# A token-level transformer layer: the set-up and the filling of the pipeline in another order

### What does this kernel compute?

```python
def _compute_levels(token_ids, num_levels):                # 32 levels
    is_open = (token_ids[..., None] == OPEN_TOKENS).any(-1)
    is_close = (token_ids[..., None] == CLOSE_TOKENS).any(-1)
    delta = is_open.astype(jnp.int32) - is_close.astype(jnp.int32)
    def step(lvl, d):
        lvl = jnp.clip(lvl + d, 0, num_levels - 1)
        return (lvl, lvl)
    ...
h = level_emb[levels] * 0.15                               # (8, 512, 256)

q, k, v = jnp.split(layernorm(h) @ w_attn, 3, axis=-1)     # 16 heads of 16
wei = jnp.einsum('bhqd,bhkd->bhqk', q, k) * hs ** (-0.5)
wei = softmax(jnp.where(causal, wei, -jnp.inf), axis=-1)
h = h + (wei @ v, heads joined) @ w_proj

def act_quant(x):
    scale = 127.0 / jnp.clip(jnp.max(jnp.abs(x), axis=-1, keepdims=True), 1e-05)
    return jnp.clip(jnp.round(x * scale), -128, 127) / scale
def weight_quant(w):
    scale = 1.0 / jnp.clip(jnp.mean(jnp.abs(w)), 1e-05)
    return jnp.clip(jnp.round(w * scale), -1, 1) / scale
g = bit_linear(layernorm(h), w1)                           # act_quant, weight_quant, 256 -> 1024
g = silu(depthwise_conv1d(g over tokens, conv_w, conv_b))  # three taps
h = h + bit_linear(g, w2)                                  # 1024 -> 256
```

### What does the change do?

In the set-up, the token test moves ahead of the embedding's statistics, the running sum ahead of `xhat`, and the products that spread level rows (`spread_group`) as well as the scores of the table ahead of v. ScalarE takes the pick matrices, `y_low`, the filling of `v_blk`, the first copy of the table's split and the first `onehot`. The split itself loses its last step, which is folded into the one before. Marks and counts of a group are two functions, and the counts of group 1 come later. In the filling, the three passes are written out: scores by columns of one batch alternate with scores by rows of the next, the values and projection of batch 0 come behind, and the rounding and clipping of the weights and the diagonals for the convolution are placed between them. TensorE gets filler products, `keep_warm(n)`, of ones by ones into a bank that is overwritten later. Four small scalings on VectorE become three-operand instructions. The loops behind `attend(0)` are the same but for these scalings.

```diff
         @block.tensor
         def _(pe):
 
+            def keep_warm(n):
+
+                row = ones[:, :].bitcast(BF16)
+                for _ in range(n):
+                    nc.tensor.matmul(bank[5][:, 0:2 * P], row[:, 0:P], row, start=True, stop=True)
+
+            pe.wait_ge(s["set_up"], 1)
+            keep_warm(14)
             pe.wait_ge(s["is_token"], 2)
             nc.tensor.matmul(bank[6][0:B, :], sign_bf[:, :], is_token[:, :], start=True, stop=True).then_inc(s["step_psum"], 1)
 
+            keep_warm(12)
             pe.wait_ge(s["cf_in"], 16)
             pe.wait_ge(s["emb_xhat"], 1)
...
             mm.then_inc(s["xhat_tp"], 1)
+            keep_warm(2)
...
             mm.then_inc(s["qk_psum"], 1)
...
+            def spread_group(g):
+
+                pick = group_pick[:, g * QH:(g + 1) * QH, :].rearrange("p b l -> p (b l)")
+                nc.tensor.matmul(bank[(4, 6)[g]][:, :], pick, level_rows[:, :],
+                                 start=True, stop=True).then_inc(s["group_psum"], 1)
+
+            pe.wait_ge(s["levels_ready"], 1)
+            pe.wait_ge(s["ident_ready"], 2)
+            pe.wait_ge(s["picks_ready"], 1)
+            for g in range(GROUPS):
+                spread_group(g)
+            keep_warm(2)
...
             mm.then_inc(s["s_psum"], 1)
...
+            for c in range(DC):
+                mm = nc.tensor.matmul(bank[2][:, 0:D], xhat_t[:, c, :], wa[:, c, 2 * D:3 * D],
+                                      start=(c == 0), stop=(c == DC - 1))
+            mm.then_inc(s["v_psum"], 1)
...
@@ -423,25 +438,45 @@
...
-            pe.wait_ge(s["levels_ready"], 1)
-            pe.wait_ge(s["ident_ready"], 2)
...
-                spread_group(g)
-            pe.wait_ge(s["low_ready"], 2)
-            pe.wait_ge(s["s_split"], 5)
...
-            attend(-3, 1)
+            keep_warm(2)
+            spread_levels(0)
+            keep_warm(5)
+            pe.wait_ge(s["low_ready"], 2)
+            pe.wait_ge(s["s_split"], 4)
+            for t in range(TT):
+                score_rows(0, t)
+                keep_warm(2)
             pe.wait_ge(s["wabs"], 2)
-            pe.wait_ge(s["set_up"], 1)
             nc.tensor.matmul(bank[7][:, 0:2], ones[:, :], wsum[:, :], start=True, stop=True).then_inc(s["wsum_psum"], 1)
-            attend(-2, 0)
-            pe.wait_ge(s["v_ready"], 2)
+            keep_warm(4)
...
+            spread_levels(1)
+            for half in range(2):
+                for c in (2 * half, 2 * half + 1):
...
+            keep_warm(6)
+            turn_max(1)
+            spread_levels(2)
+            for half in range(2):
+                for c in (2 * half, 2 * half + 1):
+                    score_cols(1, c)
+                for t in (2 * half, 2 * half + 1):
+                    score_rows(2, t)
+            pe.wait_ge(s["v_ready"], QH + 1)
+            for t in range(TT):
+                gather_values(0, 0, t)
+            turn_max(2)
+            turn_y(0, 0, 0)
+            turn_y(0, 0, 1)
             pe.wait_ge(s["wscaled"], 1)
-            pe.wait_ge(s["emb_split"], 5)
+            pe.wait_ge(s["emb_split"], 4)
             pe.wait_ge(s["wp_in"], 16)
-            attend(-1, 1)
+            project(0, 0)
+            project(0, 1)
             attend(0, 0)
             for i in range(1, B - 3):
                 attend(i, i % 2)
...
             nc.scalar.activation(head_rows[:, :], r2[0:2 * H, :], ACT.Copy).then_inc(s["low_ready"], 1)
+            act.wait_ge(s["ident_ready"], 1)
+            act.wait_ge(s["picks_set"], 2)
+            nc.scalar.activation(group_pick[:, :, :], ident_h[0:B, 0:B].unsqueeze(2).broadcast_to([B, B, L]),
+                                 ACT.Copy).then_inc(s["picks_ready"], 1)
+            columns = ident_h[:, :].rearrange("p (n l) -> p n l", l=L)
+            nc.scalar.activation(marks_pick[:, :, 0:3 * L].rearrange("p n (a l) -> p n a l", l=L),
+                                 columns.unsqueeze(2).broadcast_to([P, QH, 3, L]), ACT.Copy).then_inc(s["picks_ready"], 1)
+            nc.scalar.activation(absent_pick[:, :, 3 * L:P], columns, ACT.Copy).then_inc(s["picks_ready"], 1)
+            act.wait_ge(s["lev_chain"], 2)
+            nc.scalar.activation(y_low, c_sum, ACT.Copy, scale=-1.0).then_inc(s["low_levels"], 1)
+            nc.scalar.activation(counts_pick[:, :, :].rearrange("p n (a l) -> p n a l", l=L),
+                                 columns.unsqueeze(2).broadcast_to([P, QH, QH, L]), ACT.Copy).then_inc(s["picks_ready"], 1)
+            nc.scalar.activation(v_blk[:, :, QH * HD:], head4.unsqueeze(1).broadcast_to([P, SC, QH]),
+                                 ACT.Copy).then_inc(s["v_ready"], 1)
...
-            act.wait_ge(s["w2_in"], 16)
-            nc.scalar.activation(w2t[:, :, :].rearrange("p c d -> p (c d)"), w2_raw,
-                                 ACT.Abs, accum_out=wsum[:, 1:2]).then_inc(s["wabs"], 1)
+            act.wait_ge(s["s_psum"], 1)
+            nc.scalar.activation(t1[:, :], bank[3][:, :], ACT.Copy).then_inc(s["s_split"], 1)
+            act.wait_ge(s["level_psum"], 1)
+            nc.scalar.activation(onehot[:, 0, :], bank[0][:, :], ACT.Copy).then_inc(s["onehot_ready"], 1)
...
@@ -695,23 +751,27 @@
...
-            attend(-3, 1)
-
-            put_count(1, 1)
-            exponent(0, 0, 0)
-            exponent(0, 0, 1)
+            put_count(0, 0)
+            act.wait_ge(s["v_psum"], 1)
+            for j in range(QH):
+                nc.scalar.activation(v_blk[:, :, j * HD:(j + 1) * HD],
+                                     bank[2][:, 0:D].rearrange("p (c j d) -> p c j d", c=SC, d=HD)[:, :, j, :],
+                                     ACT.Copy, scale=head4[:, j:j + 1]).then_inc(s["v_ready"], 1)
+            act.wait_ge(s["w2_in"], 16)
+            nc.scalar.activation(w2t[:, :, :].rearrange("p c d -> p (c d)"), w2_raw,
+                                 ACT.Abs, accum_out=wsum[:, 1:2]).then_inc(s["wabs"], 1)
+            put_max(0)
+            attend(-2, 0)
+            put_count(2, 0)
+            for c in range(SC):
+                exponent(1, 1, c)
             round_weights(0, w1_raw)
-            exponent(0, 0, 2)
-            exponent(0, 0, 3)
             round_weights(1, w2_raw)
-            put_max(1)
-            attend(-1, 1)
+            put_max(2)
+            for u in range(2):
+                put_yt(0, u)
+            for u in range(2):
+                put_h1(0, u)
             attend(0, 0)
             for i in range(1, B - 3):
                 attend(i, i % 2)
...
+            nc.gpsimd.memset(y_row, 0.0).then_inc(s["lev_chain"], 1)
...
         def _(dve):
             V = nc.vector
             dve.wait_ge(s["cf_in"], 16)
+            V.tensor_copy(sign_bf[:, :], sign).then_inc(s["is_token"], 1)
+            dve.wait_ge(s["x_in"], 16)
+            V.tensor_scalar(is_token[:, :], ids[:, :], token, None, ALU.is_equal).then_inc(s["is_token"], 1)
             V.tensor_copy(ident_h[:, :], ident).then_inc(s["ident_ready"], 1)
-            V.tensor_copy(ident_bf[:, :], ident).then_inc(s["ident_ready"], 1)
-
             dve.wait_ge(s["emb_in"], 16)
             V.tensor_scalar(emb[:, :], emb[:, :], EMB_SCALE, None, ALU.mult).then_inc(s["emb_done"], 1)
             dve.wait_ge(s["emb_done"], 1)
@@ -1061,48 +1123,30 @@
             dve.wait_ge(s["emb_stat"], 2)
             V.tensor_scalar(emv[:, 2:3], emv[:, 1:2], LN_EPS, None, ALU.add).then_inc(s["emb_stat"], 1)
 
-
-            V.tensor_copy(sign_bf[:, :], sign).then_inc(s["is_token"], 1)
-            dve.wait_ge(s["x_in"], 16)
-            V.tensor_scalar(is_token[:, :], ids[:, :], token, None, ALU.is_equal).then_inc(s["is_token"], 1)
+            dve.wait_ge(s["step_psum"], 1)
+            dve.wait_ge(s["lev_chain"], 1)
+            V.tensor_tensor_scan(c_sum, bank[6][0:B, :], y_row, 0.0, ALU.add, ALU.add).then_inc(s["lev_chain"], 1)
             dve.wait_ge(s["emb_stat"], 4)
             V.tensor_scalar(xhat[:, :], emb[:, :], emv[:, 0:1], emv[:, 3:4], ALU.subtract,
                             ALU.mult).then_inc(s["emb_xhat"], 1)
-
-            V.memset(y_row, 0.0).then_inc(s["lev_chain"], 1)
-            dve.wait_ge(s["step_psum"], 1)
-            dve.wait_ge(s["lev_chain"], 1)
-            V.tensor_tensor_scan(c_sum, bank[6][0:B, :], y_row, 0.0, ALU.add, ALU.add).then_inc(s["lev_chain"], 1)
             dve.wait_ge(s["lev_chain"], 2)
-            V.tensor_scalar(y_low, c_sum, -1.0, None, ALU.mult).then_inc(s["lev_chain"], 1)
             V.tensor_scalar(y_high, c_sum, -1.0, float(L - 1), ALU.mult, ALU.add).then_inc(s["lev_chain"], 1)
+            dve.wait_ge(s["lev_chain"], 3)
+            dve.wait_ge(s["low_levels"], 1)
+            V.tensor_tensor_scan(y_row, y_low, y_high, 0.0, ALU.max, ALU.min).then_inc(s["lev_chain"], 1)
             dve.wait_ge(s["lev_chain"], 4)
-            V.tensor_tensor_scan(y_row, y_low, y_high, 0.0, ALU.max, ALU.min).then_inc(s["lev_chain"], 1)
-            dve.wait_ge(s["lev_chain"], 5)
```

(142 more changed lines are left out.)

### What does the profiler show before the change?

The page is one execution under the profiler, slowest core; times in us unless marked ns, Lnnn a source line. Parts: engine busy times, 40 slices in busy tenths (PEclk is TensorE's granted clock), DMA queues, the critical chain, the costliest instruction groups (busy, mean ns, idle before and its releaser), DMA issues.

```text
span 284.8 us, 4056 instructions
## 1 busy us (share of the span) xinstructions
PE 248.1 (87%) x1287; PEld 151.3 (53%) x1287; DVE 227.1 (80%) x397; ACT 208.5 (73%) x352; POOL 166.8 (59%) x155
## 2 busy tenths in 40 slices
PE   1936979999999999999999698989989898988483
PEld 0801165776677767666766435544635454454362
DVE  3777763397877777766589999999999999999963
ACT  3601732358777776889999999999998989899520
POOL 2000423335979797976858775977658383847713
PEclk9999999999999999999999979999999999999968
DMA  6700000000031230303000302121201002020224
GB/s 204 301 0 0 1 2 0 0 0 0 3 74 25 51 61 17 74 0 76 1 0 2 74 1 56 21 48 26 74 2 53 23 2 74 0 74 3 75 74 147
DMA packets 22214, 12.25 MB, mean 43 GB/s; under 512 B 17217, under 2 KB 21569, under 8 KB 21937
## 3 DMA queue, kind: packets, MB, share of 16 engines
q1 hardware_dynamic: 22192, 11.99, 15.4%
HBM read 3.60 MB, written 4.19 MB: 27 GB/s over the span
## 4 chain that ended last, share of the span: by engine, by line
PE 48%; ACT 26%; issue 11%; DVE 7%; POOL 3%; DMA 2%; SPq 1%; ACTq 1%; DVEq 0%; POOLq 0%
PE bank L372 10%; PE bank L395 7%; ACT pre L734 7%; ACT hid L755 5%; PE bank L358 4%; PE bank L357 4%; PE bank L337 3%; PE bank L467 3%; ACT o_copy L778 3%; PE bank L382 2%; POOL pre L990 2%; PE bank L510 2%; ACT r L725 2%; DMA wa<-in_w_attn 2%; ACT wa L725 2%
## 5 line engine op out<-in xcount | busy, mean ns | idle before, releaser
L467 PE MATMUL bank<-xs_t,w1t 128*128 128x512 f16 x256 | 63.2, 386 | 3.9 <-issue 2.4
L931 POOL TENSOR_TENSOR hid<-hid,count 128x1024 f32<-128x1024 f32 x16 | 37.5, 2357 | 39.3 <-ACT hid L633 39.2
L990 POOL TENSOR_TENSOR pre<-pre,wa 128x511 f32<-128x511 f32 x24 | 30.1, 1270 | 31.4 <-DVE pre L1267 31.4
L734 ACT ACTIVATE pre<-bank,cb,cws 128x512 f32<-128x512 f32 x56 | 43.4, 790 | 1.1
L1267 DVE SCALAR_TENSOR_TENSOR pre<-bank,cws,pre 128x511 f32<-128x511 f32 x56 | 40.3, 741 | 2.7 <-ACT pre L734 2.2
L467 PEld LDWEIGHTS bank<-xs_t,w1t 128*128 128x128 f16 x256 | 24.0, 100 | 34.2 <-issue 7.2
L372 PEld LDWEIGHTS bank<-v_blk,hid 128*128 128x128 f32 x256 | 34.2, 209 | 4.1 <-issue 2.3
L1277 DVE TENSOR_REDUCE r<-hid 128x512 f32<-128x4096 f32 x8 | 35.3, 4418 | 0.8 <-ACT hid L755 0.4
L755 ACT ACTIVATE hid<-pre 128x1024 f32<-128x1024 f32 (+1 forms) x32 | 33.8, 1056 | 2.8 <-POOL pre L990 2.7
L372 PE MATMUL bank<-v_blk,hid 128*128 128x68 f32 x256 | 35.0, 293 | 0.0
L633 ACT ACTIVATE hid<-bank 128x512 f32<-128x512 f32 x32 | 18.9, 596 | 19.3 <-PE bank L358 18.8
(11 more groups left out here) (149 smaller groups left out, 472.8 us busy)
## 6 DMA issues: line engine op xcount, KB each, us to landing
out<-h SPq DMA_DIRECT2D x7, 512.0 KB, 2.8
hid<-in_w SPq DMA_DIRECT2D x2, 1024.0 KB, 7.7
wa<-in_w_attn SPq DMA_DIRECT2D x1, 768.0 KB, 4.6
out<-h SPq DMA_DIRECT2D x2, 256.0 KB, 3.0
wp<-in_w_proj SPq DMA_DIRECT2D x1, 256.0 KB, 8.9
emb<-in_emb SPq DMA_DIRECT2D x1, 128.0 KB, 2.2
r<-in_ck SPq DMA_DIRECT2D x2, 64.0 KB, 2.0
xs_t<-x_half SPq DMA_TRANSPOSE x8, 4.2
```

Of the source, the lines that this page charges most:

```text
L467: mm = nc.tensor.matmul(bank[c % 4][:, :], w1t[:, j, c * P:(c + 1) * P], xs_t[:, b, a, :, j, :], start=(j == 0 and a == 0), stop=(j == DC ...
L734: nc.scalar.activation(pre[:, c % 4, :], bank[c % 4][:, :], ACT.Identity, bias=cb[:, c:c + 1], scale=cws[:, c, 1:2]).then_inc(tap_mid[c], 1)
L931: nc.gpsimd.tensor_tensor(e, e, count[:, r:r + 1, :].broadcast_to([P, 2, T]), ALU.mult).then_inc(s["weighted"], 1)
L990: nc.gpsimd.tensor_tensor(pre[:, c % 4, 1:T], pre[:, c % 4, 1:T], side[SIDE.index(c)][:, 1:T], ALU.add).then_inc(side_added[c], 1)
```

### What were the times without the change?

| what | before |
|---|---|
| median of 3 runs | 284.88 us (284.76 to 285.2) |
| the profiled execution: its time, its span | 286.63 us, 284.8 us |
| busy share PE / DVE / ACT / POOL | 87% / 80% / 73% / 59% |
| chain that ended last, by engine | PE 48%, ACT 26%, issue 11%, DVE 7%, POOL 3%, DMA 2% |
| PE busy in the first eight slices of 7.12 us (tenths) | 1 9 3 6 9 7 9 9 |

### What did the forecast say?

Before the loop, a VectorE chain was taken to bound until 22.92 us, then TensorE at its lower clock. Terms -7 (scores earlier), -15 (shorter filling) and +3 (late VectorE) gave -19 us, about 266 us, range 261 to 275.

### Did it help?

Change in run time: -3.3%.

The changed kernel took 276.9 us (median of 4 executions, 273.85 to 277.99) against 284.82 us (284.51 to 285.2) before. The ratio is 0.9667, 95% interval 0.9614 to 0.972: faster by 3.3%. Medians are over all executions; a ratio leaves out an execution that took over 1.5% longer than the fastest of its kernel. The forecast was 266 us with a range from 261 to 275 us, so the way was right and the gain less than half of what was expected. The changed kernel scatters more than the one before; among its executions the longer ones have the lower mean granted clock (277.46 us at 0.947, 276.34 us at 0.952, 273.85 us at 0.962).

The account below looks back on a forecast made before the run.

Parts of the forecast that it names:

- -7 - 15 + 3 = -19 us: Whole kernel: first scores 7 us earlier, filling another 15 us shorter, 3 us given back in the first whole pass; about 266 us.
- The first scores start 7 us earlier: Set-up before the first scores: marks and split fill VectorE to about 15.8 us, so scores start 7 us earlier.
- the 1.1 us that were counted for ScalarE's new copies: Set-up: ScalarE's new work was estimated to delay the q product by 1.1 us.
- The clock is at its higher level by about 8 us: TensorE in set-up: clock at its higher level by about 8 us, once fillers ahead of the first data have run.
- The filling shrinks by another 15 us: From first scores to first whole pass: 35.6 to some 21 us, VectorE and ScalarE bounding the interleaved scores; another 15 us.
- VectorE enters the first whole pass late and costs 3 us: First whole pass of the loop: VectorE enters late, with weight clipping in it; 3 us given back.
- Later stages only move: Stages behind the first whole pass: they only move, with no further term in the sum.
- The other branch: Before the loop: if TensorE's clock stays low until the loop, about 276 us; no chance given.

### Why was the prediction right about the way and wrong about the size?

The change made the kernel 3.3% faster (ratio 0.9667, 0.9614 to 0.972), 276.9 instead of 284.82 us. The forecast was 266 us by the sum -7 - 15 + 3 = -19 us, and the measured time lies outside its range of 261 to 275 us. **The main cause of the outcome:** the new order and the higher clock of the fillers bring the first scores forward by 7.8 us, but behind them the gain all but stops, because VectorE's negation of row maxima waits for GpSimd's product of exponentials and counts (2.05 instead of 0.23 us), TensorE runs idle for 2.85 us, and its clock falls to 1.2 GHz for 17 us, just where the longest products of the filling run. With those VectorE instructions taken out of GpSimd's way (row maxima kept in PSUM, other work moved behind), and no more fillers than the change has, the kernel took 267.76 us (266.49 to 268.9; ratio 0.9383 to the kernel before, 0.9321 to 0.9446).

- **"The first scores start 7 us earlier": right.** They start at 15.15 instead of 22.92 us, 7.8 us earlier. Without the fillers they start at 17.85 us, so the order is worth 5.1 us of it and the fillers' clock 2.7. The q products do start later, at 8.14 instead of 7.73 us, 0.4 instead of the 1.1 us that were counted for ScalarE's new copies; part of it is VectorE's, which has `xhat` ready later (it is turned from 6.99 instead of 6.47 us).
- **"The clock is at its higher level by about 8 us": right, and early.** The first 14 fillers take 3.17 us, 0.226 each; the next 12, from 4.58 us on, take 1.48 us, 0.123 each. With the negation put back to two operands the next 12 still take 2.27 us, and the higher level is reached at about 7 us.
- **"The filling shrinks by another 15 us": this term failed.** The filling, from the first scores to the first whole pass, shrank from 35.6 to 33.1 us, by 2.5 us. The step let a clock once high stay high through the filling, and it had no term for VectorE's wait behind GpSimd: both stood at nothing without a reason. With GpSimd's second weighing held back until the negation was done, the negation took 0.23 us (the kernel 274.75 us, 271.48 to 277.49), so it is GpSimd that makes it long. The trace of the kernel before held the warning: its negation takes 0.20 us at 26.26 us and 0.63 us at 36.66 us, and the longer one ends at 37.29 us, 0.05 us after GpSimd's product:

```profile
34.89 2.35 POOL L931 TENSOR_TENSOR hid<-hid,count 128x1024 f32<-128x1024 f32 x1 [0.59 <-ACT hid L633]
...
36.66 0.63 DVE L1150 TENSOR_SCALAR neg_max<-row_max 128x64 bf16<-128x64 f32 x1
```

- **How the lost term divides.** Bridging the first idle time with 22 more fillers kept the clock at 1.00 to 36 us and gave 271.17 us (270.49 to 273.9). Bridging a second one as well kept it high through the filling; the second whole pass then starts 4.65 us earlier than with the change (the time was 271.59 us, no better). Taking the waits away instead brings that to 7.45 us. So in these executions the clock is the larger part, and the waits themselves some 2.8 us. How long the clock stays low is open: with the negation put back to two operands, much the same idle time left the granted clock at 0.74 over the same 17 us instead of 0.50, and no run shows why.
- **What is left of the 15 us** even without those waits: the filling is then 24.7 us long (15.59 to 40.30 us), not 21, so the estimate was some 4 us too short. VectorE and ScalarE were to bound it; TensorE is busy for 21.5 of the 24.7 us, its fillers counted, VectorE for 19.2 and ScalarE for 15.3, and from 34 us on the chain of waits runs through VectorE. ScalarE does not bound it.
- **"VectorE enters the first whole pass late and costs 3 us": did not happen.** The pass took 12.94 us, as before. TensorE at its lower clock was so late itself that VectorE stood idle for 2.11 us, up to 46.97 us, just ahead of it. In the kernel without the waits the pass takes some 13.4 us (40.30 to 53.75 us), so the term was too large even there.
- **"Later stages only move": nearly.** Of the 10.4 us won at the second whole pass 9.1 are left at the end of the span. In the chain of waits sixteen of the last contractions take 3.57 us instead of 2.48 us, at a lower clock; this differs from execution to execution.
- **The other branch**, "with the clock low until the loop about 276 us", names the measured time, by luck in part. It was given for a clock that is low up to the loop; the fillers did raise it, and it was lost again half-way, for 17 us.
- **The three-operand scalings**, three in the diff, bring nothing: with the negation put back to two operands the kernel took 275.66 us (273.36 to 278.54), and the negation 2.02 us beside GpSimd. The scaling of the moments, which stands in each whole pass, has a median of 0.749 us in the new form and 0.740 us in the old, against some 0.16 us at its shortest; the five long ones of the new form each end with a GpSimd instruction.

How much of the 8 us is the order's and how much the fillers' is less certain: without any filler the kernel took 280.37 us, but its executions lie between 276.29 and 283.97 us, and the profiled one gives the order 6.3 of the 10.4 us won at the second whole pass.

### What carries over to other kernels?

When a forecast rests on a higher clock, go through the new schedule for the idle times that remain, and look at the longest duration in the trace of the short instructions that end them, not at the median. Here the longest negation before, 0.63 us, told the cause, since it ended with GpSimd's product, but not the size: the wait can be as long as what is left of that product (2.35 us). One instruction of 0.2 us, held up to 2 us, decided here over 17 us of products. Keeping a source in PSUM and moving other instructions out of that stretch, both together, was worth more than bridging the first gap with fillers (267.76 against 271.17 us). Where fillers are used, look at the idle time that they leave: six, which left 2.85 us, did not hold the clock, and 28, which left 0.47 us, did, up to the next wait.

### What did the hardware show that was not expected?

- Scalings and two-input instructions of VectorE whose tensor sources all lie in SBUF waited for the end of GpSimd's running product: the three-operand negation (2.05 us), the two-operand one (2.02 us) and the embedding table's split (2.53 instead of 0.48 us). With its source, or one of its two, in PSUM the negation took 0.23 us beside the same product, and the reductions of scores from PSUM (0.68 us) never lengthened. Not all that reads SBUF waits: the reduction of `xn`, from SBUF, took 1.21 to 1.22 us in all eight places, also in the middle of a weighing:

```profile
67.17 4.67 POOL L992 TENSOR_TENSOR hid<-hid,count 128x1024 f32<-128x1024 f32 x2
...
69.53 1.22 DVE L1232 TENSOR_REDUCE st<-xn 128x4 f32<-128x1028 f32 x1
```

  The Trainium skill, SBUF — State Buffer, section "Who interferes with whom", says that a VectorE instruction with two SBUF inputs, or in one of its two-port modes, and a GpSimd instruction that reads SBUF exclude each other, and that the second to start blocks fully; the traces agree, in the negations and the split named above.
- TensorE's clock fell after it had stood idle for 2.85 us (fall at 28.2 us, 1.4 us after work had begun again), in the kernel with 22 more fillers after 2.56 us, and in the one without any at the end of an idle time of 3.50 us. With the weighing held back it fell after 1.80 us, and once behind two idle times of 0.94 and 0.84 us; in the kernel without the waits it kept its level over 1.04 us. So the length of one idle time alone does not tell whether the clock falls, and how long it stays low differs as well. The Trainium skill, TensorE: Matmul & The Clock Gate, section "What's actually happening", has the lower level as the default that activity lifts; the 14 fillers at 0.226 us and the 12 after them at 0.123 us agree.
- The granted clock of the profile reads 1.00 until its first recorded change, even where the products show the lower level: in the kernel before, 512 columns take 0.43 us at 38.76 us and 0.21 us at 61.02 us, both under a granted clock of 1.00. Durations have to be looked at as well.
